# Key products of an even and an odd head issued alternately, in four banks, with the decay broadcasts in one bank

## The diff under test

The decay broadcasts all use bank 4, so that the broadcast of head h+1 waits for the scan of head h. The key products use banks 0 to 3 in turn. The products of heads 2c and 2c+1 are issued together, alternating head by head within each chunk, and the decay broadcasts of heads 2c+1 and 2c+2 follow them.

```diff
     for h in range(H):
-        g += [(("alpha", h), h % 2, "v_Gam", h + 1), (("kk", h), 2 + h % 2, "v_NP", h + 1)]
+        g += [(("alpha", h), 4, "v_Gam", h + 1), (("kk", h), h % 4, "v_NP", h + 1)]
...
-                for h in range(H):
-                    c, rows = h // 2, rows_of(h)
+                def decay(h):
+
                     if reused(i, ("alpha", h)):
                         pe.wait_ge(*free_at(i, ("alpha", h)))
                     ps = bank(("alpha", h))
                     pe.wait_ge(v_alpha.sem, v_alpha.at(i, 7))
-
                     product(ps[:, 0:NT * GW], alpha_sel[:, h * P:(h + 1) * P],
                             alpha3[:].rearrange("p t w -> p (t w)")).then_inc(full(("alpha", h)), 1)
-                    if reused(i, ("kk", h)):
-                        pe.wait_ge(*free_at(i, ("kk", h)))
-                    ps = bank(("kk", h))
+
+                decay(0)
+                for c in range(NC):
+
+                    both = (2 * c, 2 * c + 1)
+                    for h in both:
+                        if reused(i, ("kk", h)):
+                            pe.wait_ge(*free_at(i, ("kk", h)))
                     pe.wait_ge(v_QK.sem, v_QK.at(i, c + 1))
                     for t in range(NT):
-                        ins = product(ps[:, t * T:(t + 1) * T].rearrange("p (a k) -> p a k", a=2),
-                                      QK[rows, c, 1, TOK[t]], QK[rows, c, :, TOK[t]])
-                    ins.then_inc(full(("kk", h)), 1)
-                    meanwhile(("head", h))
+                        for h in both:
+                            rows = rows_of(h)
+                            ins = product(bank(("kk", h))[:, t * T:(t + 1) * T].rearrange("p (a k) -> p a k", a=2),
+                                          QK[rows, c, 1, TOK[t]], QK[rows, c, :, TOK[t]])
+                            if t == NT - 1:
+                                ins.then_inc(full(("kk", h)), 1)
+                    for h in both:
+                        if h + 1 < H:
+                            decay(h + 1)
+                        meanwhile(("head", h))
```

## The program it belongs to

```python
q = _causal_dwconv(x @ Wq, qcw, qcb).reshape(Bb, Tt, H, DH)      # H = 16, DH = 64, k and v alike
...
k = k * jax.lax.rsqrt(jnp.sum(k * k, -1, keepdims=True) + EPS)
alpha = jnp.exp(-jnp.exp(A_log) * jax.nn.softplus(x @ gkw + gkb + dt_bias))
...
def step(S, inp):
    qt, kt, vt, at, bt = inp
    ot = jnp.einsum('bhd,bhde->bhe', qt, S)
    ot = ot + D_param[None, :, None] * jnp.sum(qt * kt, -1, keepdims=True) * vt
    kS = jnp.einsum('bhd,bhde->bhe', kt, S)
    S_new = at_ * (S - bt_ * kt[..., :, None] * kS[..., None, :]) + bt_ * kt[..., :, None] * vt[..., None, :]
    return (S_new, ot)
```

## The kernel as it stood

| what | before |
|---|---|
| median of three runs | 7591.35 us |
| profiled execution, its own time | 7579.47 us |
| its span | 7577.7 us |
| PE busy | 5724.0 us (76%) |
| DVE busy | 4737.2 us (63%) |
| ACT busy / POOL busy | 3028.1 us (40%) / 2662.3 us (35%) |
| mean granted TensorE clock | 0.731 of full speed |
| chain that ended last | PE 38%, issue 32%, POOL 15%, DVE 10% |
| granted clock from 3080 to 3096 us, inside one head stage | 1.00, a head every 1.45 us |
| granted clock from 3096 to 3112 us, later in the same stage | 0.54, a head every 2.33 us |

### Its profile

How to read it: one execution, slowest core, us unless ns; L and a number is a source line. 1 busy time by engine, 2 the same in 40 slices (tenths; PEclk the granted TensorE clock), 3 DMA queues, 4 the chain that set the end, 5 groups by cost and what they waited for, 6 DMA issues and landing times.

```text
span 7577.7 us, 126105 instructions
## 1 busy us (share of the span) xinstructions
PE 5724.0 (76%) x40448; PEld 4010.6 (53%) x40448; DVE 4737.2 (63%) x11688; ACT 3028.1 (40%) x5605; POOL 2662.3 (35%) x2990
## 2 busy tenths in 40 slices
PE   4777777777777777777777777787777877777777
PEld 3455554555545655545555455554555544555545
DVE  5755567655676565676556765557665567665672
ACT  2344334443344443344443444434444334443343
POOL 3433333433334332343322343323433233332341
PEclk6677776877767777677777677776777767777777
DMA  1000000000000000000000000000000000000000
GB/s 64 2 2 3 3 2 2 3 3 3 3 1 3 3 3 3 2 2 3 3 3 2 2 3 3 3 2 1 3 3 3 3 1 3 3 3 3 2 2 3
DMA packets 26461, 29.73 MB, mean 4 GB/s; under 512 B 4073, under 2 KB 22769, under 8 KB 25329
## 3 DMA queue, kind: packets, MB, share of 16 engines
q1 hardware_dynamic: 25712, 20.49, 0.9%
HBM read 16.29 MB, written 4.19 MB: 3 GB/s over the span
## 4 chain that ended last, share of the span: by engine, by line
PE 38%; issue 32%; POOL 15%; DVE 10%; ACT 3%; POOLq 1%; SPq 0%; DVEq 0%; ACTq 0%; DMA 0%
PE bank L855 38%; POOL NP L589 4%; POOL Gam L617 4%; POOL Gam L614 3%; DVE NP L1380 2%; POOL NP L586 2%; DVE NP L1247 2%; DVE hn L1233 1%; POOL NP L592 1%; PE bank L859 1%; POOL frstd L655 1%; ACT Gam L744 1%; ACT NP L690 1%; DVE Gam L1399 1%; DVE lpp L1267 1%
## 5 line engine op out<-in xcount | busy, mean ns | idle before, releaser
L855 PE MATMUL bank<-QK 64*128 64x256 f32 (+1 forms) x4096 | 1323.1, 450 | 251.5 <-ACT pT L818 100.0
L855 PEld LDWEIGHTS bank<-QK 64*128 64x128 f32 (+1 forms) x4096 | 575.6, 174 | 851.7 <-ACT pT L818 254.0
L1247 DVE SCALAR_TENSOR_TENSOR NP<-bank,conv_w,NP 128x255 f32<-128x255 f32 (+2 forms) x2304 | 929.8, 472 | 78.0 <-ACT NP L690 78.0
L842 ACT ACTIVATE QK<-bank,b 128x256 f32<-128x256 f32 x1024 | 419.7, 470 | 907.7 <-PE bank L855 906.2
L855 PE MATMUL bank<-xnT,Wqkv 128*128 128x256 f32 x1536 | 556.3, 506 | 101.2 <-DVE NP L1247 53.4
L1565 DVE SCALAR_TENSOR_TENSOR moe<-bank,wsel,moe 128x128 f32<-128x128 f32 x512 | 156.0, 347 | 755.6 <-PE bank L855 755.6
L855 PE MATMUL bank<-NP,head_cols 128*32 128x256 f32 x1536 | 209.4, 489 | 523.5 <-POOL NP L586 523.4
L855 PE MATMUL bank<-mT,W 128*128 128x256 f32 x2048 | 558.4, 424 | 0.6
L744 ACT COPY Gam<-NP 32x256 f32<-32x256 f32 x512 | 321.3, 627 | 566.7 <-DVE fac L1387 562.2
L690 ACT ACTIVATE NP<-bank,conv_b,conv_w 128x256 f32<-128x256 f32 x768 | 388.6, 556 | 344.1 <-PE bank L855 344.0
L855 PE MATMUL bank<-W,QK 128*128 128x128 f32 x4096 | 505.3, 277 | 22.5 <-DVE moe L1565 22.5
(11 more groups left out here) (212 smaller groups left out, 11312.2 us busy)
## 6 DMA issues: line engine op xcount, KB each, us to landing
xin<-in_x SPq DMA_DIRECT2D x33, 128.0 KB, 2.0
out<-moe SPq DMA_DIRECT2D x32, 128.0 KB, 2.5
W<-in_W SPq DMA_DIRECT2D x1, 2048.0 KB
NP<-in_c_q_sel SPq DMA_DIRECT2D x1, 1536.0 KB, 8.3
NP<-in_c_k_sel SPq DMA_DIRECT2D x1, 1536.0 KB, 11.5
NP<-in_c_alpha_sel SPq DMA_DIRECT2D x1, 1024.0 KB, 5.0
Wqkv<-in_Wq SPq DMA_DIRECT2D x1, 512.0 KB, 12.3
Wqkv<-in_Wk SPq DMA_DIRECT2D x1, 512.0 KB, 12.9
```

Of the source, the lines that this page charges most:

```text
L842: ins = s.activation(h1[:, n % 2, f, :], ps[:, q, :], ACT.Gelu_apprx_tanh, bias=b1[:, n, f:f + 1])
L855: return mm(out_, lhsT, rhs, start=first, stop=last)
L1247: v.scalar_tensor_tensor(acc[:, n % 2, m, j:T], ps[:, m, 0:T - j], conv_w[:, kind, c, PAD - j:KT - j], acc[:, n % 2, m, j:T], ALU.mult, AL ...
```

## Timing with the edit

Change in run time: -2.4%.

The changed kernel takes 7420.09 us (median of 4 runs, 7417.18 to 7428.07) against 7604.94 us of the kernel before (4 runs, 7580.45 to 7622.06, the three already known among them): ratio 0.976, 95% interval 0.973 to 0.979. Thirteen later runs of the kernel before gave 7584.96 us, so the gain is 165 to 185 us, 2.2 to 2.4%. The profiled execution took 7428.07 us, with a span of 7426.3 us.

A forecast was written before the change was run, and what follows sets the result against it. It took TensorE at the low clock, making VectorE wait in the head stage, as the bound. Low-clock pairs give 2.4 us per sequence, the last head 0.5: about 2.9 x 32 = 90 us, hence 7500 us, range 7380 to 7610.

The forecast's parts named there:

- Eight slots of 0.5 us become about five, 2.5 us per pair: Head stage, TensorE's key matmuls at the low clock: only neighbours of different heads overlap, so 2.5 us per pair instead of 4.0.
- The low-clock cycle of a pair: Head stage: 0.33 + 2.5 + 0.43 + 0.7 + 0.1, about 4.1 us against 4.66, saving 0.6 us per pair.
- The last head of a sequence: End of the head stage: its product is ready before its scan, adding 0.5 us of gain per sequence.
- VectorE needs about 1.45 us per head; at the high clock TensorE just keeps up: Head stage: scan and two products take VectorE 1.45 us per head; only low-clock parts make it wait.
- 264 us of idle time before the scans is the most to be had: Head stage: VectorE's waits before scans, 264 us in all or 8.2 us per sequence, cap the gain.
- About half of the heads are at the low clock: Head stage: share read from idle time, 13 us per sequence at full low clock; gives 2.4 us gain per sequence.
- Nearly all should reach the end: Whole kernel: the head stage lies in series with the block solve, so nearly all of about 90 us shortens the total.
- The new dependence: Single decay bank in the head stage: an even head's broadcast waits for the odd head's scan, within the 4.1 us cycle.
- The other side: Head stage: f32 products do not overlap; pair 5.6 us low, 3.5 high clock; 7780 us; chance of slower 0.13.

## Review

### Why the prediction was right, and which of its terms were off

The prediction was 7500 us with a range of 7380 to 7610; 7420 us was measured. The direction was right, and so was its main mechanism, that products of the two row halves overlap. The gain was about twice as large, 165 to 185 us against 91 foreseen. The near miss of the total owes something to luck: the head stage gained 191 us instead of about 90, and 40 us of that were lost again outside it, neither of which I had foreseen.

**The main cause.** TensorE computes the key products of an even head (rows 0 to 63) and of an odd one (rows 64 to 127) at the same time, once no decay broadcast stands between them and each pair finds two free banks. With both heads in the same row half, everything else as changed, the kernel took 7858 us instead of 7420. With the overlap but the old banks it took 7770 us, with the new banks but the old order 7575 us, against 7585 us of the kernel before. So neither part alone gave a gain that the medians show; both together gave 2.2 to 2.4%. The banks alone are not without effect: single executions went down to 7457 us, where TensorE held the high clock through most head stages. What the overlap adds is a stage that stays short at the low clock: 29.2 us for a sequence that has it throughout, against 37.8 us with the banks alone and before, and 26.3 us for a late sequence.

**"Eight slots of 0.5 us become about five, 2.5 us per pair": the step that failed.** I held that only neighbours in the order of issue overlap. The slots became four: 2.0 us from the first key matmul to the next broadcast. With the four of the even head issued first and the four of the odd head after them, the time was the same, 7421 us. The low-clock cycle of a pair was 3.52 us, not 4.1, against 4.66 before, and saved 1.14 us instead of 0.6. A sequence at the low clock throughout gained 8.6 us (37.8 to 29.2), not 5.3. The last head of a sequence, counted at 0.5 us of that, gave 0.63: from its scan to the end of the stage 2.88 us before and 2.25 after.

**"VectorE needs about 1.45 us per head; at the high clock TensorE just keeps up": wrong.** VectorE needs 1.37 us, so at the high clock, too, it was being held up. The 1.45 us was a loop through two banks: the key product of a head waited until VectorE had read the one of two heads earlier. VectorE's idle time did not show it, but the releaser of TensorE's weight loads did. Four banks remove it; with the banks alone a head took 1.37 us at the high clock.

**"264 us of idle time before the scans is the most to be had": not reached, but wrong as a bound.** That idle time fell by 150 us, the one before the products by 17, and the stage by 191. The other 24 us are gaps too short for the idle column, the 0.08 us per head above.

**"About half of the heads are at the low clock": near, partly by luck.** 209 of 512 were so throughout, 41%. The idle time that it was read from, 8.2 us of a possible 13, gives 63%; but 125 of the 264 us stood before the scans of three heads (the third, fifth and fifteenth of a sequence) that come behind small pieces of other work on TensorE, and so tell little of the clock. By the counts the overlap gives about 105 pairs x 1.14 = 120 us (the last heads are among them) and the banks 280 high-clock heads x 0.08 = 22 us, an estimate. Of the remaining 49 us of the stage, some 39 go with a smaller share of low-clock pairs, 44 of 256: in the kernel that issues the even head whole and then the odd one, 105 of 256 pairs were at the low clock, the stages were 39 us longer and the total time the same. About 10 us stay unassigned.

**"Nearly all should reach the end": right, less 40 us.** The stages lost 191 us and the span 151. The rest grew by 40 us as its granted clock fell from 0.733 to 0.715; the projections' matmuls, for one, took 546 ns instead of 506. Why the clock fell there stays open.

**The new dependence, an even head's broadcast waiting for the odd head's scan in the single decay bank: right.** 0.33 us from broadcast to key products, 2.0 for these, 0.43 until the odd head's scan starts, 0.7 for the scan and 0.06 to the next broadcast make the measured 3.52. At the high clock it costs next to nothing in the middle of a stage, where heads follow each other every 1.37 to 1.44 us. Of the 114 us of idle time that are left before the scans, 102 stand before those of the second, fourth and sixteenth head of a sequence: the first pair, and two pairs in front of which TensorE has a small piece of other work.

**The other side.** I named 7780 us for products that do not overlap. The kernel with that overlap taken away took 7858 us. Its pair cost 5.22 us at the low clock, not 5.6, and 3.21 at the high one, not 3.5; more of its pairs (166 of 256) were at the low clock than the half that I had counted with.

### What to carry to other kernels

Matmuls that use half of the array's rows should come in pairs, one from each half, with no other matmul between them and with banks enough that both can start while the pair before is still being read. Check both parts together: here the banks alone left the median where it was, and the overlap alone made the kernel slower. And where an engine seems just busy, look at the releasers of the engine that feeds it: a loop through too few banks can hide in gaps that no idle column counts.

### What the runs showed of the hardware

- f32 matmuls of 64 rows in different row halves and different banks start 7 ns apart in the changed kernel (13 ns where the heads are issued one after the other; both at either clock) and run together; eight take the time of four, 2.08 us against 3.78 in one half, both at the low clock. The Trainium skill, "TensorEngine Tiling (Array Packing)", section "Key Properties", says that different tiles can load weights and multiply in parallel; the traces agree.
- Matmuls of different halves do not start in the order of the program: the first of the odd head started 13 ns after the first of the even head, ahead of the even head's other three, and the last matmuls of the two heads, which raise their semaphores, started 14 ns apart. The Trainium skill, "TensorE: Matmul & The Clock Gate", section "The mechanism", says that matmuls start and end strictly in program order. These records differ from it, and the total time, equal to that of the alternating order, bears them out.
- The time outside the head stage moved by 49 us between kernels that are equal there (6527 to 6576 us), and the granted clock there moved with it: 0.736 with 6527 us for the overlap in the old banks, 0.733 with 6536 before the change, 0.728 with 6537 for both heads in one half, 0.726 with 6538 for the heads one after the other, 0.714 with 6558 for the banks alone, 0.715 with 6576 for the changed kernel. The changed kernel and the one with the heads one after the other took the same time although their stages differ by 39 us; a late sequence took 228.7 us in both, and also with the banks alone wherever its stage was the short one. That a lower clock outside the stage makes up for the shorter stage is what the traces suggest; why it falls so was not settled.
